# A two-layer edge-attention kernel: fp32 aggregate in layer 2, and layer 1's row normalisation on ScalarE

### What is the reference?

```python
def gatv2_layer(x, Ws, bs, Wd, bd, attn, src, dst):
    hs = (x @ Ws + bs).reshape(N, H, HD)
    hd = (x @ Wd + bd).reshape(N, H, HD)
    hs_e = hs[src]
    e = jax.nn.leaky_relu(hs_e + hd[dst], SLOPE)
    logits = jnp.einsum('ehd,hd->eh', e, attn)
    m = jax.ops.segment_max(logits, dst, num_segments=N)
    ex = jnp.exp(logits - m[dst])
    s = jax.ops.segment_sum(ex, dst, num_segments=N)
    alpha = ex / s[dst]
    out = jax.ops.segment_sum(alpha[..., None] * hs_e, dst, num_segments=N)
    return jax.nn.elu(out).reshape(N, DM)
h = x                                # x: the normalised input
for l in range(L):
    h_new = gatv2_layer(h, Wsrc[l], bsrc[l], Wdst[l], bdst[l], attn[l], src, dst)
    h = layer_norm(h_new + h, ln_w[l], ln_b[l])
return layer_norm(h, on_w, on_b)     # then x = x + this, and x = x + ffn(layernorm(x))
```

### What was edited?

Three things change. In layer 2 the flag `split` becomes false: VHI and VLO are not made, M is fp32, and TensorE multiplies M with HS itself in fp32. In layer 1 the two normalisations of gathered rows move from VectorE, as (x - mean) * rstd, to ScalarE, as x * rstd + (-mean * rstd); the node phase writes -mean * rstd into the table for this. At the end of layer 2 GpSimd issues the last tile's addition of x ahead of the scatter of the tile before it.

```diff
@@ node phase, ScalarE @@
-                        eng.activation(stat[:, q, :, 0], minus[:, q, 0, :], ACT.Copy)
-                        eng.activation(stat[:, q, :, 1], rstd[:, 1 - q, G:2 * G], ACT.Copy).then_inc(s_stat, 1)
+                        eng.activation(stat[:, q, :, 1], rstd[:, 1 - q, G:2 * G], ACT.Copy).then_inc(s_str, 1)
+                        eng.wait_ge(s_str, b.n + 1)
+                        for g in range(G):
+                            op = eng.activation(stat[:, q, g, 0:1], minus[:, q, 0, g:g + 1], ACT.Copy,
+                                                scale=stat[:, q, g, 1:2])
+                        op.then_inc(s_stat, 1)
@@ layers @@
-                                tile_rows=tile_rows, split=(True, True)),
+                                tile_rows=tile_rows, split=(True, False)),
@@ edge layer, GpSimd @@
+        def add_x(t):
+            c = t.slot(4)
+            eng.tensor_copy(idx_r[:, c:c + 1], dst_idx[:, bass.ds(t.n, 1)]).then_inc(s_ir, 1)
+            wait_apart(eng, s_passed, (s_ir, t.n + 1), (s_x1, t.n + 1))
+            eng.indirect_dma_start(U[c][:, :], None, x_in, bass.IndirectOffsetOnAxis(
+                ap=idx_r[:, c:c + 1], axis=0), bounds_check=N - 1, oob_is_err=False, compute_op=ALU.add).then_inc(
+                s_xr[c], 16)
...
-            if (t := i.of(-6)).inside(ET) and final:
...
+            if (t := i.of(-6)).inside(ET) and final and not (t.fixed and t.r == ET - 1):
+                add_x(t)
+                if t.fixed and t.r == ET - 2:
+                    add_x(t.of(1))
@@ edge layer, ScalarE @@
+        def normalise(side, t):
+            if side == 0:
+                data, stat, turn, arrived = XS[t.slot(4)], SS[t.slot(4)], t.turn(4), s_xs[t.slot(4)]
+            else:
+                data, stat, turn, arrived = XD[t.slot(8)], SD[t.slot(4)], t.turn(8), s_xd[t.slot(8)]
+            eng.wait_ge(arrived, turn * 32 + 32)
+            eng.activation(data[:, :], data[:, :], ACT.Identity, bias=stat[:, 0:1], scale=stat[:, 1:2]).then_inc(
+                s_nrm[side], 1)
...
+            if (t := i.of(2)).inside(ET) and first:
+                normalise(0, t)
             if (t := i).inside(ET):
                 eng.wait_ge(s_z, t.n * 2 + 2)
                 eng.activation(ZC[q][:, HALF:D], pZ[:, 1, 0:HALF], ACT.Copy, scale=Z_SCALE).then_inc(s_zc, 1)
+            if (t := i.of(2)).inside(ET) and first:
+                normalise(1, t)
-        pipeline(eng, body, -1, ET, LEAD, TAIL, TURN)
+        pipeline(eng, body, -2, ET, LEAD, TAIL, TURN)
@@ edge layer, VectorE @@
-        def normalise(side, t, data, stat, arrived):
-            eng.wait_ge(arrived, t.turn(4 if side == 0 else 8) * 32 + 32)
-            eng.tensor_scalar(data[:, :], data[:, :], stat[:, 0:1], stat[:, 1:2], ALU.add, ALU.mult).then_inc(
-                s_nrm[side], 1)
...
-            if first:
-                if (t := i.of(2)).inside(ET):
-                    normalise(0, t, XS[t.slot(4)], SS[t.slot(4)], s_xs[t.slot(4)])
-                if (t := i.of(2)).inside(ET):
-                    normalise(1, t, XD[t.slot(8)], SD[t.slot(4)], s_xd[t.slot(8)])
```

More of the change, by code:

```diff
@@ L556, in gat_and_quantised_ffn @@
                 "sum", "var", "ln", "root", "t", "new", "c1", "y1", "c2", "y2", "c3", "full", "minus", "sq", "plus"))
-            s_stat, s_stout = sem("n_stat"), [sem(f"n_stout{j}") for j in range(2)]
+            s_str, s_stat, s_stout = sem("n_str"), sem("n_stat"), [sem(f"n_stout{j}") for j in range(2)]
             s_sumb, s_n2, s_passed = sem("n_sumb"), sem("n_n2"), sem("n_passed")
```

### What did one profiled run look like?

One profiled execution on the slowest core, in us unless ns is written; L12 is line 12 of the kernel. 1 busy time (PEld: TensorE's weight loads), 2 busy tenths in 40 slices (PEclk: granted clock), 3 DMA queues, 4 the chain that ended last, 5 costly groups with the idle time before them and its releaser, 6 DMA issues. The chain is left out here.

```text
span 2126.6 us, 31000 instructions
## 1 busy us (share of the span) xinstructions
PE 1622.0 (76%) x8099; PEld 793.2 (37%) x8099; DVE 1822.1 (86%) x3729; ACT 1414.3 (67%) x3493; POOL 679.6 (32%) x755
## 2 busy tenths in 40 slices
PE   0147676767589999999999199999998998605887
PEld 0012121212145555555554055444444444303443
DVE  6599999999549999999999349999989999946998
ACT  3689999998535565555555236766767776646885
POOL 0000000000164555555541324455455555340000
PEclk9755555555689999999999599999999999857998
DMA  5667777776385666666662467678877778336996
GB/s 188 212 198 234 228 240 222 245 232 196 105 177 118 125 129 135 142 126 137 145 134 61 123 132 121 134 137 155 139 140 146 153 147 150 68 64 248 339 344 229
DMA packets 359824, 355.95 MB, mean 167 GB/s; under 512 B 293495, under 2 KB 304816, under 8 KB 359682
## 3 DMA queue, kind: packets, MB, share of 16 engines
q1 hardware_dynamic: 321666, 228.95, 41.5%
q0 software_dynamic: 34560, 116.03, 24.8%
q10 hardware_dynamic: 3456, 9.44, 1.3%
HBM read 161.26 MB, written 123.90 MB: 134 GB/s over the span
## 5 line engine op out<-in xcount | busy, mean ns | idle before, releaser
L1148 PE MATMUL L_pZ<-W,L_hT 128*128 128x384 f16 x5760 | 1001.1, 329 | 0.0
L1148 PEld LDWEIGHTS L_pZ<-W,L_hT 128*128 128x128 f16 x5760 | 540.5, 98 | 394.3 <-issue 66.8
L642 PE MATMUL pX<-X,ident 128*128 128x384 f32 x320 | 253.4, 893 | 0.0
L640 PE MATMUL pX<-bias,pick 15*128 15x384 bf16 x160 | 76.5, 478 | 220.3 <-DVE Y L672 187.4
L771 ACT ACTIVATE junk_sq<-Y,minus 128x768 bf16<-128x768 f32 x240 | 220.5, 920 | 4.8 <-DVE minus L717 4.8
L623 POOL DMA_DIRECT2D Y<-norm_b x40 | 34.2, 856 | 509.9 <-ACT Y L760 509.9
L1261 ACT ACTIVATE L_GA<-L_pA,L_rs 128x96 f32<-128x96 f32 x720 | 168.1, 348 | 4.4 <-DVE L_rs L1356 4.3
L1144 PE MATMUL L_pZ<-bias,pick 15*128 15x384 bf16 x320 | 105.4, 329 | 84.9 <-DMA L_hT<-L_XH 65.1
L640 PEld LDWEIGHTS pX<-bias,pick 15*128 15x128 bf16 x160 | 15.6, 98 | 386.6 <-issue 283.2
L1210 ACT ACTIVATE L_VHI<-L_HS 128x776 f16<-128x776 f32 x80 | 68.1, 851 | 124.3 <-DVE L_HS L1315 124.3
L1243 ACT ACTIVATE L_vlog<-L_var 128x3 f32<-128x3 f32 (+1 forms) x83 | 16.9, 203 | 187.1 <-DVE L_var L1350 187.1
(11 more groups left out here) (211 smaller groups left out, 3668.1 us busy)
## 6 DMA issues: line engine op xcount, KB each, us to landing
X<-in_x_dram SPq DMA_DIRECT2D x39, 768.0 KB, 6.7
h_table<-Y SPq DMA_DIRECT2D x39, 768.0 KB, 9.7
x_table<-Y SPq DMA_DIRECT2D x39, 768.0 KB, 8.1
fX<-x_table SPq DMA_DIRECT2D x39, 768.0 KB, 5.1
out_dram<-fO SPq DMA_DIRECT2D x39, 768.0 KB
Y<-norm_b POOLq DMA_DIRECT2D x40, 384.0 KB, 5.4
L_KR<-tile_rows SPq DMA_DIRECT2D x80, 64.0 KB, 3.4
L_hT<-L_XH SPq DMA_TRANSPOSE x320
```

What stands on the lines that cost most here:

```text
L640: eng.matmul(pX[:, g, h, 0:HALF], pick[:, 2 * L, :], bias[:, h * HALF:(h + 1) * HALF], start=True, stop=False)
L642: op = eng.matmul(pX[:, g, h, 0:HALF], ident[:, :], X[c][:, g, h * HALF:(h + 1) * HALF], start=False, stop=True)
L1148: op = eng.matmul(pZ[:, h, 0:HALF], hT[side][part][slot][:, c, :], W[side][wpart][:, c, h * HALF:(h + 1) * HALF], start=False, stop=c == K ...
```

### What were the times without the change?

| | before |
|---|---|
| median of 3 runs, us | 2139.5 (2135.25 to 2139.71) |
| profiled execution, us | 2128.7 |
| its span, us | 2126.6 |
| TensorE busy | 1622.0 us, 76% |
| VectorE busy | 1822.1 us, 86% |
| ScalarE busy | 1414.3 us, 67% |
| GpSimd busy | 679.6 us, 32% |

### What was predicted before the run?

TensorE was taken to bound layer 1 and VectorE layer 2, where TensorE would become the limit. Layer 2's 24 us, less 3 in the node phase, plus 3 in the tail, gave about 24 us gained: 2116 us, range 2101 to 2133.

### Faster or slower?

New time over old: 0.9756, so faster.

The kernel after the change took 2087.3 us in the median (2083.1 to 2089.5) against 2139.6 us before (2135.3 to 2141.7). The ratio is 0.9756, with a 95% interval of 0.9734 to 0.9777, so the change is worth about 52 us. The forecast was a gain of 24 us, with a range that ended at 2101 us: the direction was right and the size was less than half of what came.

What follows compares the result with a forecast made beforehand.

Steps and rivals of the forecast that it cites:

- VectorE is layer 2's limit and that taking VLO's 0.96 us off it shortens the tile: Layer 2: VectorE's big operations follow almost without gap; without VLO it needs about 14.75 us a tile, against 15.7.
- ScalarE's copy and its wait come off: Layer 2: the change also takes VHI, 0.85 us, and its wait for HS off ScalarE; no gain counted for it.
- layer 2's tile goes from 15.7 to 15.1 us, 24 us over the layer: Layer 2's steady tiles: TensorE becomes the limit at 14.85 to 15.2 us; 39 times 0.6 is 24 us gained.
- fp32 costs TensorE some, but less than it frees: Layer 2's aggregate: fp32 halves take 1.3 to 1.65 us against 0.66 us for four fp16 matmuls, 0.65 to 1.0 more.
- the forecast's way to a slower kernel: Layer 2: an fp32 half costs 1.65 us at full clock too; tile 16.8 us, about 2183 us; slower given 0.07.
- layer 1 gains nothing: Layer 1: TensorE-bound at 14.2 us a tile, so moving two normalisations from VectorE to ScalarE counts 0.
- the node phase loses 3 us to ScalarE's extra operations: Node phase: extra wait and small operations add about 0.5 us a block on ScalarE; 3 us lost over 40 blocks.
- the tail of layer 2 gives 3 us: End of layer 2: without the split and with the early addition of x, about 3 us come back.

### Why was the prediction wrong?

**The main cause.** Layer 2's steady tile fell from 15.88 to 14.70 us because ScalarE no longer waits for the weighted values HS and copies them to fp16 (VHI, the high half; VLO, the low half, was VectorE's). That wait and copy closed a loop through two engines: VectorE worked for some 10.7 us from the low half of the destination rows to the weighting, then ScalarE for 4.9 us from there to the high half of the next destination rows, and once the first tiles had used up their lead (before, the first four still came every 14.02 us) neither could run ahead, so a tile took 15.6 us though no engine was full. With only that wait and a dead copy of the same size put back, layer 2 took 604.6 us from first to last aggregate, against 606.2 us before and 566.0 us after. Without them ScalarE starts its squares as soon as VectorE has the means, some 1.2 us before the weighting ends; the loop, 13.55 us, is shorter than TensorE's list, and TensorE, busy for 484.23 of 485.2 us, sets the tile.

**The step that VectorE is layer 2's limit and that taking VLO's 0.96 us off it shortens the tile: it failed in its mechanism.** The big operations did follow one another closely, but VectorE was busy for 479.56 of 524.1 us and waited some 0.58 us in 31 of 33 tiles for ScalarE, a wait that the forecast passed over. VLO ran while ScalarE's half of the loop was under way. With VLO gone and the wait and copy of ScalarE kept, the median tile was 15.62 us against 15.66 us before, with TensorE's list alone taking 14.66 us. A dead operation of VLO's size in the kernel after the change does cost time, 16.5 us over the layer and 14.90 us in the median tile, because there the loop is out of the way and VectorE's list becomes the longest: VectorE waits for ScalarE's copy no more, and in 27 tiles TensorE waits for VectorE's logits before it can load them. So the two prices don't add.

**That ScalarE's copy and its wait come off was listed as a by-product.** It was the lever. ScalarE was busy for 365.45 of 524.1 us, 70%, so it looked harmless; its order, not its load, held the others. In the kernel after the change a dead copy put back without the wait cost nothing (14.66 us in the median tile), the wait put back without the copy 0.1 us, and both together 1 us.

The Trainium skill (Perfetto Trace Analysis, Identifying the Most-Contended Engine) takes the engine with the highest occupancy as the one to work on, and judges TensorE by other measures than its busy time. Here that pointed at VectorE, busy for 92% of layer 2's steady stretch, and the runs show that the removal of VLO's work alone gave nothing. The Trainium skill (Perfetto Trace Analysis, Optimization Strategy) also has one look for the gaps on that engine and for what they wait on; the gap of 0.58 us ahead of the low half of the destination rows was the right lead, and this case's runs agree.

**The step that layer 2's tile goes from 15.7 to 15.1 us, 24 us over the layer: the mis-sized term.** It measured 40.2 us between first and last aggregate, 39 of them in the 33 steady tiles, at 1.18 us each. Both ends were off. The 15.7 us came from two gaps; the mean of 33 gaps was 15.88 us, as some ran to 17 and 19 us. The 15.1 us came from a TensorE tile of 14.2 us and 0.65 to 1.0 us for fp32. TensorE's list is 14.02 us, as the first four tiles of layer 2 before show: the 14.2 us of layer 1 held waits behind VectorE, and once the normalisation had moved every tile of layer 1 ahead of the drain came at 14.01 or 14.02 us. The fp32 aggregate added 0.64 us to that, the low end of the estimate. And once TensorE set the pace, gaps of 16 to 19 us were gone but for one of 18.1 us in the kernel with the fp32 aggregate alone, though VectorE still waited up to 3.2 us for a late carry row: TensorE, which set the pace, waited 1.0 us in all.

**The step that fp32 costs TensorE some, but less than it frees: right.** The four fp16 matmuls took 0.66 us a tile, the two fp32 ones 0.66 + 0.64 = 1.3 us, and the forecast's way to a slower kernel (1.65 us for each half at full clock) didn't come: four records took 1.47 us together at a granted clock of 1.00, and 2.96 us at 0.50. The forecast read the two records of an fp32 product as two passes; one such product cost 0.65 us, as much as four fp16 ones of 0.165 us. The Trainium skill (FP8 and Floating Point Precision, TensorE Precision Notes) counts four passes for a true fp32 product; twice the time for half as many products agrees with it.

**The step that layer 1 gains nothing: nearly right for the time, not for the trace.** By itself the move of the normalisation measured a ratio of 1.0006 (0.9989 to 1.0024). In the trace the aggregates of layer 1 span 7.8 us less and the phase some 4 us less, the start of the pipeline taking back a part; that this doesn't show in the time of the kernel leaves its worth between about 5 us slower and 2 us faster.

**The step that the node phase loses 3 us to ScalarE's extra operations: not seen.** A block takes 11.76 us before and after; the extra operations fit into the half microsecond in which ScalarE waited. The phase did end 3.4 us later, but so it did, by 5 us, with the fp32 aggregate as the only change, where the node phase was the old one.

**The step that the tail of layer 2 gives 3 us: it gave 6.5 us.** From the last aggregate to the feed-forward 61.8 us became 55.3 us. The last scatter of rows used to follow the one before it by 10.2 us, with its own addition of x in between; now it follows by 3.5 us, as these two pairs of GpSimd's timeline show, before and then after:

```profile
1897.49 1.03 POOL L1124 DMA_INDIRECT x_table<-L_U,L_idx_o  x1 [4.04 <-DMA L_U<-in_x_dram,L_idx_r]
...
1907.68 1.03 POOL L1124 DMA_INDIRECT x_table<-L_U,L_idx_o  x1 [4.91 <-DMA L_U<-in_x_dram,L_idx_r]
```

```profile
1857.18 1.05 POOL L1134 DMA_INDIRECT x_table<-L_U,L_idx_o  x1 [1.29 <-DMA L_U<-in_x_dram,L_idx_r]
1860.71 0.99 POOL L1134 DMA_INDIRECT x_table<-L_U,L_idx_o  x1 [0.94 <-DMA L_U<-in_x_dram,L_idx_r]
```

With the fp32 aggregate alone, without the early addition, the pair stayed 10.2 us apart and the tail took 61.9 us, so the reordering is what shortened it.

**What stays open.** The fp32 aggregate alone measured a gain of 35 us between the medians and 38 us by the ratio (0.9823, 0.9796 to 0.9851), the tail shows 6.5 us and layer 1 about none, against 52 us for all (0.9734 to 0.9777). The rest of 7 to 11 us lies within the intervals and was not settled; the median of the kernel before was itself 2139.6 us beside the whole change and 2135.9 us beside its parts. The runs with dead operations or the wait put back are single executions. That TensorE's wait for VLO set the tile was not tried on the kernel before; in the kernel after, where that wait doesn't exist, the long tile came back without it.

### What carries over to other kernels?

When two engines stand at 92% and none is full, look for a turn of work that passes through both: follow one operation to its next occurrence across engines, and add up the pieces that can't overlap. A wait early in an engine's in-order list holds back what stands behind it, so an engine that is busy for 70% can be part of the turn that sets the pace; a removed operation is priced by whether it lies on that turn, not by its duration. Take the time of a tile from all tiles of the steady stretch, and the floor of an engine from a stretch in which it waits for nothing.

### What did the runs show of the hardware that was not expected?

Two fp32 matmuls of 388 columns make four records on TensorE and took 1.47 us from first to last at a granted clock of 1.00 (2.96 us at 0.50), yet lengthened the tile by only 0.64 us against four fp16 ones. Tiles were far more regular once TensorE set the pace: in the kernel after, VectorE still waited for the carry row's transfer in five tiles of the steady stretch, up to 3.2 us, but 35 of the 37 gaps ahead of the drain were 14.66 or 14.67 us, where they had run from 14.0 to 19.1 us before. It is not a rule without exception: with the fp32 aggregate alone four such gaps were 15.1 to 15.4 us and one 18.1 us.
